# Attention stage: the subtraction that forms the low half of the probabilities runs on GpSimd in every unit

**Profile.** One profiled execution on the slowest core, in us unless ns is written; L12 is line 12 of the kernel. 1 busy time (PEld: TensorE's weight loads), 2 busy tenths in 40 slices (PEclk: granted clock), 3 DMA queues, 4 the chain that ended last, 5 costly groups with the idle time before them and its releaser, 6 DMA issues. The chain is left out here.

```text
span 3101.9 us, 85331 instructions
## 1 busy us (share of the span) xinstructions
PE 2558.2 (82%) x33785; PEld 1693.5 (55%) x33785; DVE 2254.3 (73%) x3443; ACT 1342.5 (43%) x1627; POOL 1506.9 (49%) x800
## 2 busy tenths in 40 slices
PE   3479887888788978888788879887888888968996
PEld 2245554555455645555455545554556555656885
DVE  8567776778677767787677767776777777446874
ACT  4134443444344434444444434443444344525662
POOL 2035554656455546565465545554655565811001
PEclk9789999999999999999999999999999999988998
DMA  2441213121312131112202131213121300050000
GB/s 96 112 122 36 66 56 82 36 66 36 102 38 64 36 103 37 51 50 61 77 31 71 49 89 36 66 56 82 36 66 36 95 2 2 2 147 18 2 2 10
DMA packets 98563, 172.21 MB, mean 56 GB/s; under 512 B 10280, under 2 KB 87664, under 8 KB 92656
## 3 DMA queue, kind: packets, MB, share of 16 engines
q1 hardware_dynamic: 94864, 162.46, 18.3%
q10 hardware_dynamic: 3296, 4.10, 0.4%
HBM read 100.72 MB, written 65.81 MB: 54 GB/s over the span
## 5 line engine op out<-in xcount | busy, mean ns | idle before, releaser
L527 POOL TENSOR_TENSOR att_prob_low<-att_prob 128x1024 f16<-128x1024 f32 x704 | 1454.3, 2067 | 1188.2 <-ACT att_prob L734 1156.1
L797 DVE TENSOR_REDUCE att_part<-all_banks 128x1 f32<-128x512 f32 (+1 forms) x1920 | 1228.7, 666 | 602.5 <-PE all_banks L568 592.0
L734 ACT ACTIVATE att_prob<-all_banks 128x1024 f32<-128x1024 f32 x960 | 968.4, 1009 | 1251.0 <-PE all_banks L593 1203.4
L568 PE MATMUL all_banks<-att_kc,att_qc 128*128 128x512 f16 (+1 forms) x1920 | 726.2, 382 | 421.6 <-DVE att_part L797 343.2
L592 PE MATMUL all_banks<-att_qc,att_kc 128*128 128x512 f16 (+1 forms) x1888 | 722.0, 382 | 0.7 <-issue 0.7
L593 PE MATMUL all_banks<-att_qd,att_kd 128*128 128x512 f16 (+1 forms) x1888 | 721.9, 382 | 0.0
L810 DVE TENSOR_TENSOR att_prob_low<-att_prob 128x1024 f16<-128x1024 f32 (+1 forms) x256 | 612.2, 2392 | 34.5 <-ACT att_prob L734 28.7
L608 PEld LDWEIGHTS all_banks<-att_v,att_prob 128*128 128x128 bf16 x7552 | 541.7, 99 | 125.8 <-ACT att_prob L734 11.1
L608 PE MATMUL all_banks<-att_v,att_prob 128*128 128x65 f16 x7552 | 597.4, 193 | 3.7 <-ACT att_prob L734 3.7
L610 PE MATMUL all_banks<-att_v,att_prob 128*128 128x64 f16 x7552 | 599.1, 195 | 0.9 <-issue 0.9
L610 PEld LDWEIGHTS all_banks<-att_v,att_prob 128*128 128x128 bf16 x7552 | 508.8, 98 | 103.1 <-issue 1.5
(11 more groups left out here) (274 smaller groups left out, 2152.8 us busy)
## 6 DMA issues: line engine op xcount, KB each, us to landing
att_v<-v_all SPq DMA_DIRECT2D x16, 1870.5 KB
att_kc<-k_high SPq DMA_DIRECT2D x32, 928.5 KB, 10.8
v_all<-att_stage_v SPq DMA_DIRECT2D x112, 258.0 KB, 2.5
att_kd<-k_low SPq DMA_DIRECT2D x16, 928.5 KB, 15.5
k_high<-att_stage_h SPq DMA_DIRECT2D x98, 128.0 KB, 1.7
k_low<-att_stage_l SPq DMA_DIRECT2D x98, 128.0 KB, 1.9
prep_ctx<-in_ctx SPq DMA_DIRECT2D x5, 640.0 KB, 11.8
later_ctx<-in_ctx SPq DMA_DIRECT2D x1, 3200.0 KB
```

The lines of the kernel that those rows point to most:

```text
L527: pool.tensor_tensor(prob_low[g % NL][:, :], p, p.bitcast(BF16)[:, 1:4 * BANK:2], op=ALU.subtract).then_inc(split_pool, 1)
L568: pe.matmul(X[n % 2][:, 0:kwidth(c)], qc[:, e, j * P:(j + 1) * P], kc[:, e, c * BANK:c * BANK + kwidth(c)], start=True, stop=True).then_in ...
L734: act.activation(o, i, ACT.Exp, scale=SCALE).then_inc(exp_done, 1)
L797: dve.tensor_reduce(part[:, j, c:c + 1], X[n % 2][:, 0:kwidth(c)], axis=AX.X, op=ALU.max)\
```

**Timings so far.**

| quantity | value |
|---|---|
| median of 3 runs | 3104.51 us (3103.67 to 3106.13) |
| profiled execution, own time | 3103.7 us |
| its span, first to last instruction | 3101.9 us |
| mean granted TensorE clock | 0.962 |
| PE busy | 2558.2 us, 82% |
| DVE busy | 2254.3 us, 73% |
| ACT busy | 1342.5 us, 43% |
| GpSimd busy | 1506.9 us, 49% |

**Reference program.**

```python
kv_input = jnp.concatenate([x, lat], axis=1)      # 6404 + 1024 keys
q, k, v = lat @ Wq, *jnp.split(kv_input @ Wkv, 2, axis=-1)   # 16 heads of 64
dots = jnp.einsum('bhid,bhjd->bhij', q, k) * scale
attn = jax.nn.softmax(dots, axis=-1)
out = jnp.einsum('bhij,bhjd->bhid', attn, v)
```

**Modification.** The condition `by_pool`, DVE's `split` and the two semaphores `split_dve` and `split_pool` go. GpSimd makes the subtraction in all 60 units of a head, the tails (4 partitions by 512) too. One semaphore `low_split` counts the subtractions; PE and ACT wait on it. Ahead of a tail and at the first unit of a half, GpSimd also waits for its own earlier subtractions to be done.

```diff
-        def by_pool(g):
-            return g % 4 != 1 and g % SIDE != PAIRS
...
             def head(b):
                 for g in range(UNITS):
-                    if by_pool(g):
-                        pool.wait_ge(exp_done, EXP0 + b * UNITS + g + 1)
-                        pool.wait_ge(low_done, LOW0 + b * UNITS + g - 2)
-                        p = prob[g % NP][:, :]
-                        pool.tensor_tensor(prob_low[g % NL][:, :], p, p.bitcast(BF16)[:, 1:4 * BANK:2],
-                                           op=ALU.subtract).then_inc(split_pool, 1)
+                    pool.wait_ge(exp_done, EXP0 + b * UNITS + g + 1)
+                    pool.wait_ge(low_done, LOW0 + b * UNITS + g - 2)
+                    if g % SIDE == 0:
+                        pool.wait_ge(low_split, SPLIT0 + b * UNITS + g)
+                    n, w = (TAIL, BANK) if g % SIDE == PAIRS else (P, 2 * BANK)
+                    p = prob[g % NP][0:n, :]
+                    if g % SIDE == PAIRS:
+                        pool.wait_ge(low_split, SPLIT0 + b * UNITS + g)
+                    pool.tensor_tensor(prob_low[g % NL][0:n, 0:w], p[:, 0:w], p.bitcast(BF16)[:, 1:2 * w:2],
+                                       op=ALU.subtract).then_inc(low_split, 1)
...
             def apply_low(b, e, g):
-                wait_split(pe, b, g)
+                pe.wait_ge(low_split, SPLIT0 + b * UNITS + g + 1)
...
             def exp(b, g):
                 act.wait_ge(scored, b * UNITS + g + 1)
                 act.wait_ge(high_done, HIGH0 + b * UNITS + g - 2)
-                wait_split(act, *((b, g - 3) if g >= 3 else (b - 1, g - 3 + UNITS)))
+                act.wait_ge(low_split, SPLIT0 + b * UNITS + g - 2)
...
                     if t is not None:
                         split_task(i + 1, t)
-                    if not by_pool(g):
-                        split(b, g)
                     if slots:
                         take(m, n + 1)
```

More of the change, by code:

```diff
@@ L347, in stage_attention @@
         O = pers.banks[:, 7, 0:4 * (DH + 1)]
-        names = ("y_ready y_copied y_split constants filled scored exp_done split_dve split_pool high_done low_done "
+        names = ("y_ready y_copied y_split constants filled scored exp_done low_split high_done low_done "
                  "max_scored max_taken top_ready top_spread top_placed inverted normalized").split()
         s = {n: sc.sem(n) for n in names}
-        (y_ready, y_copied, y_split, constants, filled, scored, exp_done, split_dve, split_pool, high_done, low_done,
+        (y_ready, y_copied, y_split, constants, filled, scored, exp_done, low_split, high_done, low_done,
          max_scored, max_taken, top_ready, top_spread, top_placed, inverted, normalized) = (s[n] for n in names)
@@ L360, in stage_attention @@
         FIRST_L = [prob[n // 2][:, :].bitcast(F16)[:, (n % 2 * 2 + 1) * BANK:(n % 2 * 2 + 2) * BANK] for n in range(NF)]
-        EXP0, HIGH0, LOW0, SPLIT0, POOL0, NORM0, OUT0 = 2, 3, 3, 2, 1, 1, 32
+        EXP0, HIGH0, LOW0, SPLIT0, NORM0, OUT0 = 2, 3, 3, 3, 1, 32
         SIDE = PAIRS + 1
@@ L396, in full_tiles @@
             return sum(t < FULL_TILES for t in vtiles(n))
-        def by_pool(g):
-            return g % 4 != 1 and g % SIDE != PAIRS
-        POOL_SPLITS = sum(by_pool(g) for g in range(UNITS))
-        DVE_SPLITS = UNITS - POOL_SPLITS
-        def wait_split(eng, b, g):
-            if by_pool(g):
-                eng.wait_ge(split_pool, POOL0 + b * POOL_SPLITS + sum(by_pool(x) for x in range(g + 1)))
-            else:
-                eng.wait_ge(split_dve, SPLIT0 + b * DVE_SPLITS + sum(not by_pool(x) for x in range(g + 1)))
         def slots_at(b, e, g):
@@ L514, in _ @@
             pool.wait_ge(filled, 1)
-            pool.memset(spare[:, 0:1], 0.0).then_inc(split_pool, POOL0)
+            pool.memset(spare[:, 0:1], 0.0).then_inc(low_split, SPLIT0)
             for r in range(NR):
@@ L803, in finish_max @@
                    .then_inc(top_ready, 1)
[L805 to L812, removed]
             def normalize_half(b, h):
@@ L843, in _ @@
             dve.memset(spare[:, 2:3], 0.0).then_inc(max_taken, 2)
-            dve.memset(spare[:, 3:4], 0.0).then_inc(split_dve, SPLIT0)
             for r in range(NR):
```

**After the run.** Run time went down by 11.8%.

The changed kernel takes 2738.74 us (median of 4 runs, 2737.88 to 2743.41) against 3104.64 us before (median of 4 runs, 3103.67 to 3106.13): a ratio of 0.8824, 95% interval 0.8809 to 0.8839. The profiled execution took 2738.75 us, its span is 2737.0 us, and the granted TensorE clock is 0.963 as against 0.962.

What follows compares the result with a forecast made beforehand. PE was taken to set the attention stage's pace, with one large wait made by DVE's subtraction. The sum was 3104.5 - 343 (wait gone) + 35 (given back) = 2797 us, range 2745 to 2875 us.

Steps and rivals of the forecast that it cites:

- PE's wait before its next slot of scores is made by DVE's subtraction and goes: In attention, DVE's subtraction between two row maxima delays PE's next slot, 343.2 us over the kernel; nearly all should go.
- 343.2 us off: On the path, PE's whole wait for row maxima, 343.2 us over 960 units, was counted as time saved.
- 35 us given back by short waits and GpSimd's pace: About 35 us lost again: short units without a projection come near GpSimd's pace, and small waits remain.
- GpSimd's long subtractions come from DVE's, and it keeps up: GpSimd's subtractions up to 2.72 us (median 1.89) come from DVE's beside them and go; GpSimd handles a quarter more units.
- The way to a slower kernel, 2.72 us for each GpSimd subtraction beside any DVE work: If any DVE work lengthens GpSimd's subtractions, 928 need 2710 us for the stage, ending near 3210 us; chance of slower 0.04.

**Why the prediction was right in its mechanism and short in its sum.**

The main cause of the 366 us: in 224 units DVE's subtraction stood between the two row maxima and delayed the second, for which PE waits with its next slot of scores. Each stood there 2.61 us, of which only 1.22 us is its own work; the rest, 1.39 us, is waiting for GpSimd's running subtraction. With GpSimd's subtractions cut to one column and DVE's left whole, the old kernel took 2807.2 us instead of 3102.0: without the waiting 295 us go, and DVE's own 1.22 us still cost 68 us (2807.2 less 2738.7). These are not fixed shares of the two: with DVE's subtraction cut to one column and the waiting left, the old kernel took 2869.6 us instead of 3102.9, 233 us less. Alone, DVE's own work costs 68 us and the waiting 131 us; together they cost 366 us, because about 0.95 us of delay in a unit costs PE nothing and is used up only once.

The Trainium skill, page "SBUF — State Buffer", section "Who interferes with whom", has a rule for it: a DVE instruction with two SBUF inputs contends with a GpSimd instruction that reads SBUF, the contention is over an exclusive lock, and the order of issue decides which of the two is blocked. The traces agree: DVE's subtraction, cut to one column, ended within 0.02 us of GpSimd's, after 1.11 us in one place and 1.77 us in another, and a GpSimd subtraction that started 0.86 us before the end of a whole one on DVE took 2.61 us instead of 1.89. The same section says that DVE's `tensor_reduce` never contends on trn2. Here an unused reduction of 1024 columns, put between the two row maxima of the changed kernel, took 1.21 us beside GpSimd's 1.89 us, and none of GpSimd's grew longer than 1.90 us.

- **PE's wait before its next slot of scores is made by DVE's subtraction and goes.** Right. It fell from 343.2 to 23.0 us, and an unused full-width subtraction put back in its place, with all real ones on GpSimd, led to 3080.8 us in a single run, with a wait of 329.6 us.
- **343.2 us off.** This is the step that failed: the size of the term. The prediction took PE's idle time before the slots of scores as the whole price of the stops. PE's busy sum also fell by 42.5 us (2558.2 to 2515.7) with the same matmuls. The likely reason, which no run here isolates, is this. A 512-column matmul is shown with 0.38 us while the next one starts 0.22 us after it (704.89, 705.11 and 705.33 us in the trace before), so each stop of PE also shows about 0.17 us of the last matmul as busy, and there are 213 stops fewer (251 to 38), 36 us. The other kernels fit it roughly: their PE busy times, each times its mean granted clock, lie above the changed kernel's by 0.15 to 0.25 us for each further stop. The wait of the weight loads for the same takes fell by 358.0 us (403.6 to 45.6), closer to the 366 us. It was the better row to count with: with the unused full-width subtraction the kernel took 342.1 us more than the changed one, the weight loads' wait was 343.3 us longer and the matmuls' 306.6 us; with DVE's subtraction cut to one column these were 130.9, 136.6 and 83.6 us.
- **35 us given back by short waits and GpSimd's pace.** The second, smaller part of the miss: somewhat too much. What stayed is 23.0 us of waits for row maxima and 2.9 us of PE's waits for GpSimd. In the last head GpSimd does run close to its limit (136.2 us busy of 145 between 2210 and 2355 us), but PE too is busy there for 139.9 us. In sum 343.2 less 23.0 plus 42.5 is 362.7 us, nearly the measured 366; the forecast had 308 (343 less 35), and the result lies 6 us under its range of 2745 to 2875 us.
- **GpSimd's long subtractions come from DVE's, and it keeps up.** Right. Its 928 full ones take 1.893 us on average and 1.90 us at most, where the 704 before averaged 2.07 us.
- **The way to a slower kernel, 2.72 us for each GpSimd subtraction beside any DVE work.** It did not come about: row maxima read from PSUM leave GpSimd alone, and so did the reduction over SBUF.
- **What the prediction did not see.** It put 612.2 us of subtractions down as DVE's work and noticed the queue only on GpSimd's side. That the same full-width instruction takes 2.17 us in one place (699.36 us) and 2.83 us in another (1002.32 us) is the same queue seen from DVE, and it is more than half of the instruction's length (1.39 of 2.61 us). The sum did not suffer, since the whole instruction went.
- **Order.** The subtraction moved behind the second row maximum, all work and engines as before, gave 2879.5 us instead of 3102.9: 223 us without taking any work off DVE. The amount of DVE's work was thus not the limit. But that run also changed when DVE meets GpSimd (the subtraction took 1.94 us on average instead of 2.61), so how much of the 223 us is order alone stays open.

**What to carry to other kernels.**

Look at an instruction's length at different moments before you call it work: where DVE and GpSimd both subtract from SBUF, as here, and one ends just when the other does, or a fixed time after it, suspect a queue, whose waiting is counted as busy. Cutting such an instruction to half saves only its own share (an unused subtraction of half the width on DVE still took 2.02 us, of the full width 2.55 us). What paid here was to keep the two-input work over SBUF on one of the two engines, and to let the other read PSUM. For an instruction between a consumer's two releases the price is its length beyond a slack, the delay that costs nothing. Here that was about 0.95 us: 366 us in 224 units is 1.63 us for each full subtraction of 2.61 us, and the one-column subtraction of 1.53 us cost 0.58 us. So look at the order on the engine as well as at its load.

**What the runs showed that was not expected.**

- One column on DVE took 1.53 us on average, against 0.15 us for the shortest one: a small instruction inherits the whole rest of GpSimd's running one.
- The blocking goes both ways: beside DVE's subtraction GpSimd's took 2.61 us instead of 1.89 us, and in the kernel before up to 2.87 us.
- The cost of a stop of PE is more than PE's idle time before it: 320.2 us less idle (343.2 to 23.0) came with 42.5 us less busy.
